# Splitting layer two's evacuation over two engines, one residual step, an early pass over banks 0 and 1, and GpSimd for one group's low halves

## The chip, the core and the metric

The kernel runs on one NeuronCore of one Trainium2 chip. A core has TensorE (PE: matmuls, with weight loads shown as PEld), VectorE (DVE), ScalarE (ACT), GpSimd (POOL) and SyncE (SP, which here only issues DMAs). The metric is the device time of the whole program in microseconds; lower is better. All arrays of a batch of 32 images go through one launch.

## The reference, cut to what matters

```
h  = concat(patches(x) @ W.T + b, txt)                 # (32, 196 + 77, 192)
h  = h + attention(layernorm(h))                       # 12 heads of 16, a bias by bucket of distance, softmax, projection
h  = h + ffn(layernorm(h))
ffn(x): h = kan_layer(x, w1)  (192 -> 512);  h = kan_layer(h, w2)  (512 -> 192)
kan_layer(x, w): basis = cubic B-spline basis of x with 16 control points;  einsum('ndk,odk->no', basis, w)
```

Each image has 273 tokens. The two KAN layers are most of the matrix work: 192·16 and 512·16 rows of contraction. The kernel keeps basis and weights as pairs of f16 numbers (a high and a low half) and forms high·high + high·low + low·high, so that the result has f32-like accuracy.

## The kernel before, in words

Everything is on one core, and the loop runs over images. One round of the loop works on three images at once: it does the attention of image i, the patch embedding and q, k, v of image i + 1, and the spline feed-forward (`back`) of image i - 1; the residual of image i - 2 (`res`) opens the round. The five engines have separate instruction streams that meet only at semaphores. The order inside a round is a table, `PLACE` (from line 357): for each engine and kind of step the places in that engine's stream. The rounds at the start and the end of the batch are ordered by a planner, `plan_body`, from the costs in `tasks`.

**The feed-forward.** Layer one has 24 blocks of 128 rows of contraction, done as 12 "slots" of two blocks. A slot is a basis tile that DVE writes (one of four buffers, L1195), and PE multiplies it into four PSUM banks, `pf[0..3]`, one for each 128 hidden channels (L850): step `half k` is the first block of slot k (12 matmuls), step `slot 0,k` is the second (12). Then ACT copies the four banks to `x2` (`hidden 0..3`, L1005). The spline's pieces for the next layer are worked out from `x2` in groups: `prep g` is a chain of 11 DVE steps d0 to d10 and 16 ACT steps a0 to a15. Steps a8 to a11 are the indices (L991) and a12 to a15 the high halves of four value tiles (L997); `low g,0..3` (L1174) subtracts each high half from the f32 value to give the low half. Group 0 is the input of layer one, groups 1 and 2 are the two halves of `x2`. Layer two has 32 slots (`slot 1,k` and `slot 2,k`, 18 matmuls each, L860 and L864) that add into `pf[0]` and `pf[1]`. `ffn_out` (ACT, L1013) copies these two banks to SBUF, three `res` steps transpose them on PE (L878, L880) into `pf[2]` and `pf[3]` in turn, and DVE adds each to `hres` (L1208), which SP sends out. The third `res` reuses the bank of the first and so waits for DVE's first add. POOL makes `hres` from `hA` (`keep`, L1268), the next `hA` (`hb`, L1261) and the root of the layer norm (L1253).

**The attention.** `pair w` (PE, L765; L768 for the two single tiles) makes scores for two tiles in `ps[0]` and `ps[1]`, `bias w` on DVE is six additions of masks (L1087) and two maxima (L1098), `scores u` on ACT is the exponential (L938), `pT u` is a transposition of three blocks on PE (L778) and its copy on ACT (L949), and `pv` (L791, L800) multiplies by v. `pair w` must wait until ACT has read both banks, and `pT u` on PE until ACT has copied the transposition before it. `tok` (L724) is the patch embedding, and it uses `pf[2]` and `pf[3]`, so it waits for `hidden 3`. `qs` (L1072) is a small product on DVE.

**What sets the order around the change.** On PE the round before opens `res 0, res 1, res 2, pair 0, half 0, slot 0,0`. The four `hidden` steps all wait for the last matmul of slot 0,11, and `prep 1` waits for `hidden 1`. On DVE the four `low 0` steps are the last of the round.

## Time and profile before

| | |
|---|---|
| three runs | 4312.05 us median, 4311.85 to 4315.04 |
| the profiled execution | 4298.22 us, its span 4296.4 us |
| PE busy | 3973.0 us, 92% of the span |
| weight loads (PEld) | 3056.9 us, 71% |
| DVE busy | 3227.4 us, 75% |
| ACT busy | 2030.3 us, 47% |
| POOL busy | 151.1 us, 4% |
| mean granted TensorE clock | 0.949 of full speed |
| `low` on DVE (L1174) | 384 times 764 ns |

The clock is the share of TensorE's full speed (2.4 GHz) that the chip granted: it is either 1.00 or 0.5 (1.2 GHz), and a stretch with both shows a value between. A matmul is pipelined, so consecutive matmuls overlap in the timeline: a group's start-to-start distance is what it costs. "[1.72 <-ACT x L1013]" behind a row means that the engine sat idle for 1.72 us before it, until ACT's instruction of line 1013 on `x` released it.

### The profile page before, as it was taken

What the parts mean: (1) busy time and instruction counts of PE and PEld (TensorE: products, weight loads), DVE (VectorE), ACT (ScalarE), POOL (GpSimd) and SP (SyncE); (2) the same over time, 40 slices, a digit from 0 to 9 for tenths busy, and PEclk for the clock granted to TensorE, in tenths of its full rate; (3) what the DMA queues carried; (4) which work ended last, traced back from release to release, by engine and by line L of the source; (5) the groups of instructions that cost most, each with busy time, mean ns of one, the idle gap of its engine ahead of it and who ended that gap; (6) DMA issues with size and microseconds to landing.
All of it is one profiled execution on the core that took longest, in us unless ns stands there. A gap on an engine that the chain in (4) does not pass through costs nothing. (4 is left out here: it accounts for less than half of the span.)

```text
span 4296.4 us, 114197 instructions
## 1 busy us (share of the span) xinstructions
PE 3973.0 (92%) x42464; PEld 3056.9 (71%) x42464; DVE 3227.4 (75%) x7785; ACT 2030.3 (47%) x4869; POOL 151.1 (4%) x133
## 2 busy tenths in 40 slices
PE   4799999999999999999999999999999999999997
PEld 2576777776777777777777777777777777777776
DVE  5677778877778777778877778877778777778875
ACT  3554444554444544444554444554444554445542
POOL 0000000000000000000000000000000000000000
PEclk6699999999999999999999999999999999999998
DMA  3000000000000000000000000000000000000000
GB/s 151 1 7 10 10 4 10 10 7 10 10 4 10 10 7 10 10 4 10 10 7 10 10 4 10 10 7 10 10 4 10 10 7 10 10 4 10 4 2 5
DMA packets 18667, 49.63 MB, mean 12 GB/s; under 512 B 1818, under 2 KB 13552, under 8 KB 17872
## 3 DMA queue, kind: packets, MB, share of 16 engines
q1 hardware_dynamic: 18128, 42.11, 2.9%
q8 instruction: 379, 6.21, 0.6%
q14 instruction: 160, 1.31, 0.1%
HBM read 35.39 MB, written 6.71 MB: 10 GB/s over the span
## 5 line engine op out<-in xcount | busy, mean ns | idle before, releaser
L850 PE MATMUL pf<-basis,w_sb 128*128 128x273 f16 x9216 | 1255.8, 290 | 13.8 <-DVE basis L1195 12.3
L860 PE MATMUL pf<-basis,w_sb 128*64 128x273 f16 x16384 | 1165.5, 286 | 16.0 <-DVE basis L1200 16.0
L850 PEld LDWEIGHTS pf<-basis,w_sb 128*128 128x128 f16 x9216 | 890.1, 99 | 341.1 <-issue 90.9
L860 PEld LDWEIGHTS pf<-basis,w_sb 128*64 128x64 f16 x16384 | 914.1, 109 | 152.6 <-issue 47.1
L1087 DVE SCALAR_TENSOR_TENSOR ps<-masks,ps 128x176 f32<-128x176 f16 (+1 forms) x1536 | 491.2, 388 | 503.0 <-PE ps L765 499.9
L949 ACT ACTIVATE pT_sb<-pt 91x384 f32<-91x384 f32 (+1 forms) x832 | 396.7, 477 | 973.1 <-PE pt L778 963.8
L1200 DVE SCALAR_TENSOR_TENSOR basis<-idx,val 128x546 f32<-128x546 f16 x1024 | 705.7, 722 | 64.6 <-PE pf L864 55.9
L938 ACT ACTIVATE probs<-ps,nmax 128x273 f32<-128x273 f32 (+1 forms) x832 | 397.5, 481 | 724.8 <-DVE nmax L1098 506.9
L778 PE MATMUL pt<-ident,probs 128*91 128x128 f32 (+1 forms) x2496 | 448.3, 290 | 66.5 <-ACT pT_sb L949 62.0
L778 PEld LDWEIGHTS pt<-ident,probs 128*91 128x91 f32 (+1 forms) x2496 | 318.4, 164 | 203.2 <-issue 172.0
L765 PE MATMUL ps<-kx,q 32*128 32x277 f32 x1536 | 301.6, 470 | 58.1 <-ACT probs L938 57.0
L1098 DVE TENSOR_REDUCE nmax<-ps 128x1 f32<-128x273 f32 (+1 forms) x832 | 328.6, 432 | 2.2
L724 PE MATMUL pf<-tokw_sb,x_sb 128*91 128x192 f32 (+1 forms) x1152 | 253.6, 381 | 59.0 <-DVE h_sb L1033 27.6
L1174 DVE TENSOR_TENSOR val<-vtmp,val 128x546 f16<-128x546 f32 x384 | 280.2, 764 | 30.5 <-ACT val L997 27.6
L864 PE MATMUL pf<-basis,w_sb 128*64 128x273 f16 x2048 | 298.9, 285 | 0.0
L997 ACT ACTIVATE val<-vtmp 128x546 f16<-128x546 f32 x384 | 293.3, 809 | 3.9 <-DVE vtmp L1166 2.0
L991 ACT ACTIVATE idx<-x 128x546 f16<-128x546 f32 x384 | 229.3, 647 | 116.1 <-DVE basis L1200 116.1
L724 PEld LDWEIGHTS pf<-tokw_sb,x_sb 128*91 128x91 f32 (+1 forms) x1152 | 185.7, 167 | 105.8 <-DVE h_sb L1033 27.9
L791 PE MATMUL po<-pT_sb,v 91*32 91x128 f32 x4608 | 234.0, 289 | 10.6 <-ACT oT L955 8.9
L1087 DVE SCALAR_TENSOR_TENSOR ps<-ident,ps 128x128 f32<-128x128 f32 x768 | 236.3, 353 | 0.0
L765 PEld LDWEIGHTS ps<-kx,q 32*128 32x128 f32 x1536 | 121.8, 194 | 131.0 <-ACT probs L938 71.5
L1195 DVE SCALAR_TENSOR_TENSOR basis<-idx,val 128x273 f32<-128x273 f16 x512 | 193.0, 436 | 22.5 <-PE pf L850 22.2
(111 smaller groups left out, 3704.6 us busy)
## 6 DMA issues: line engine op xcount, KB each, us to landing
x_sb<-xT SPq DMA_DIRECT2D x32, 588.0 KB, 3.7
w_sb<-w SPq DMA_DIRECT2D x2, 6144.0 KB, 26.6
out<-hres SPq DMA_DIRECT2D x32, 204.8 KB
h_sb<-txt SPq DMA_DIRECT2D x32, 57.8 KB
tokw_sb<-tok_w SPq DMA_DIRECT2D x1, 576.0 KB
wqkv_sb<-wqkv SPq DMA_DIRECT2D x1, 432.0 KB
masks<-mask_in SPq DMA_DIRECT2D x1, 160.0 KB
wproj_sb<-wproj SPq DMA_DIRECT2D x1, 144.0 KB
```

The lines of the kernel that those rows point to most:

```text
L724: mm = nc.tensor.matmul(tok_ps[t % 2][0:n, :], x_sb[:, c, TT * t:TT * t + n], tokw_sb[:, c, :], start=(c == 0), stop=(c == KP - 1))
L765: mm = nc.tensor.matmul(bank[:, 0:NX], q[rows, half, par, i0:i0 + P], kx[rows, half, :], start=True, stop=True)
L778: mm = nc.tensor.transpose(pt[0:TT, P * jb:P * jb + m], probs[0:m, u % S_BUF, cols(jb)], ident[0:m, 0:m])
L850: mm = nc.tensor.matmul(pf[b][:, 0:N], w, x, start=(c == 0 and n_ == 0), stop=(c == 23 and n_ == 2))
L860: nc.tensor.matmul(pf[m][side, 0:N], w[:, side], x, start=first_mm, stop=last_mm)
L864: mm = nc.tensor.matmul(pf[1][64 * half:64 * half + 64, 0:N], w2_16[:, c, 2 * P:2 * P + 64], e[:, N * half:N * half + N, LO], start=False, ...
L938: act(probs[0:m, u % S_BUF, :], ps[u % 2][0:m, 0:N], ACT.Exp, bias=nmax[0:m, u % S_BUF:u % S_BUF + 1], accum_out=rsum[0:m, sum_at(u):sum_a ...
L949: act(pT[:, u % PT_BUF, :].rearrange("p (b i) -> p b i", b=3)[:, :, 0:m], pt[0:TT, 0:3 * P].rearrange("p (b i) -> p b i", b=3)[:, :, 0:m], ...
L997: act(val16[:, g % 2, m, :, HI], vtmp[:, m, :], ACT.Copy).then_inc(s_ca, 1)
L1087: ve.scalar_tensor_tensor(s[:, j0:j0 + w], near, s[:, N + 2 - n:N + 3 - n], s[:, j0:j0 + w], ALU.mult, ALU.add).then_inc(s_fix, 1)
L1098: ve.tensor_reduce(nmax[0:m, u % S_BUF:u % S_BUF + 1], ps[u % 2][0:m, 0:N], AX_X, ALU.max, negate=True).then_inc(s_max, 1)
L1200: op = ve.scalar_tensor_tensor(basis[:, n % E_BUF, :], idx[:, st, m, :], IDX0 + k // 4, val[:, st, m, :], ALU.is_equal, ALU.mult)
```

## The change

Four edits, and a new order.

1. `ffn_out` is split: ACT copies `pf[0]` and DVE copies `pf[1]`, each with a semaphore of its own.
2. `res` is one step on PE: the six matmuls write two thirds into `pf[2]` and one third into `pf[3]`, with no wait in between; DVE adds in two steps (384 and 192 columns). The first `half` waits for these adds only before it writes bank 2.
3. For the last four slots of layer one (`EARLY` = 8 to 11) the work is cut by bank and not by block: steps `early 8..11` do both blocks for banks 0 and 1, steps `slot 0,8..11` do both blocks for banks 2 and 3 afterwards. `hidden 0` and `hidden 1` wait for the last `early`, `hidden 2` and `3` for the last slot.
4. `low 0,0..3` run on GpSimd, a `tensor_tensor` each on the same tiles.

`PLACE` is another table for all engines, the zT jobs come ahead of the v jobs, and the planner's hop is 0.16 in place of 0.1. The number of matmuls is the same.

```diff
-HOP = 0.1
+HOP = 0.16
+EARLY = 8
...
-RING = [(kind, t) for kind, n in (("rT", 2), ("proj", NT), ("q", 2), ("k", 2), ("v", NT), ("zT", NT)) for t in range(n)]
+RING = [(kind, t) for kind, n in (("rT", 2), ("proj", NT), ("q", 2), ("k", 2), ("zT", NT), ("v", NT)) for t in range(n)]
...
             if o in ("a1", "d2"):
-                last = ("dve", ("low", (g - 1) % 3, 3))
+                last = ("dve" if g != 1 else "pool", ("low", (g - 1) % 3, 3))
                 first = [before(*last) if g == 1 else last]
             add(e, ("prep", g, o), 0.56 if e == "act" else 0.41 if o in ("d0", "d2") else 0.68,
                 0.66 if e == "act" else 0.46 if o in ("d0", "d2") else 0.73, *first,
                 *[(name[x[0]], ("prep", g, x)) for x in needs])
         for o in range(4):
-            add("dve", ("low", g, o), 0.66, 0.73, ("act", ("prep", g, f"a{12 + o}")))
+            add("dve" if g else "pool", ("low", g, o), 0.66 if g else 1.35, 0.73 if g else 1.4,
+                ("act", ("prep", g, f"a{12 + o}")))
...
-                if g == 0:
-                    first = [before("act", ("ffn_out", 0)), ("dve", ("res", NT - 1))] if k == 0 else []
-                    add("pe", ("half", k), 1.45, 1.5, ("dve", ("slot", g, k)), *first)
-                add("pe", ("slot", g, k), 1.45 if g == 0 else 1.09, 1.5 if g == 0 else 1.2, ("dve", ("slot", g, k)),
-                    ("pe", ("half", k)) if g == 0 else None,
-                    ("act", ("hidden", 1)) if g == 1 and k == 0 else None)
+                if g == 0 and k < EARLY:
+                    first = [before("act", ("ffn_out", 0)), before("dve", ("ffn_out", 1)), ("dve", ("res", 1))]
+                    add("pe", ("half", k), 1.45, 1.5, ("dve", ("slot", g, k)), *(first if k == 0 else []))
+                    add("pe", ("slot", g, k), 1.45, 1.5, ("dve", ("slot", g, k)))
+                elif g:
+                    add("pe", ("slot", g, k), 1.09, 1.2, ("dve", ("slot", g, k)),
+                        ("act", ("hidden", 1)) if g == 1 and k == 0 else None)
+                elif k == SLOTS[0] - 1:
+                    for m in range(EARLY, SLOTS[0]):
+                        add("pe", ("early", m), 1.45, 1.5, ("dve", ("slot", g, m)))
+                    for m in range(EARLY, SLOTS[0]):
+                        add("pe", ("slot", g, m), 1.45, 1.5, ("dve", ("slot", g, m)))
         for b in range(HB):
-            add("act", ("hidden", b), 0.46, 0.56, ("pe", ("slot", 0, SLOTS[0] - 1)), before("act", ("prep", 0, "a0")))
-        add("act", ("ffn_out", 0), 0.78, 0.9, ("pe", ("slot", 2, SLOTS[2] - 1)),
-            ("dve", ("prep", 0, "d1")) if has_front else None, ("act", ("prep", 0, "a11")) if has_front else None)
+            add("act", ("hidden", b), 0.46, 0.56, ("pe", ("slot", 0, SLOTS[0] - 1) if b >= 2 else ("early", SLOTS[0] - 1)),
+                before("act", ("prep", 0, "a0")))
+        for e, m in (("act", 0), ("dve", 1)):
+            add(e, ("ffn_out", m), 0.4, 0.5, ("pe", ("slot", 2, SLOTS[2] - 1)),
+                ("dve", ("prep", 0, "d1")) if has_front else None, ("act", ("prep", 0, "a11")) if has_front else None)
...
+        add("pe", ("res", 0), 0.95, 1.05, before("act", ("ffn_out", 0)), before("dve", ("ffn_out", 1)))
+        for n in range(2):
+            add("dve", ("res", n), 0.31 if n else 0.5, 0.36 if n else 0.55, ("pe", ("res", 0)), before("pool", ("keep", 0)))
...
+        "low": (4, 5, 6, 7),
...
-        "half": (4, 6, 9, 13, 17, 22, 25, 31, 35, 38, 43, 46),
...
+        "half": (5, 7, 10, 13, 19, 22, 26, 29),
...
+        "early": (32, 34, 36, 37),
...
-        s_ffn = sem("s_ffn")
+        s_ffn = [sem("s_ffn_act"), sem("s_ffn_dve")]
+        s_early = sem("s_early")
...
-                    eng.wait_ge(s_res, i * NT)
+                    eng.wait_ge(s_res, i * 2)
...
-                if kind in ("half", "slot"):
-                    g, k = (0, step[1]) if kind == "half" else step[1:]
+                if kind in ("half", "early", "slot"):
+                    g, k = step[1:] if kind == "slot" else (0, step[1])
                     n = SLOT0[g] + k
                     eng.wait_ge(s_basis, i * NSLOT + n + 1)
                     e = basis16[:, n % E_BUF, :, :]
                     if kind == "half" and k == 0:
-                        wait(eng, s_ffn, i * 2)
-                        wait(eng, s_res, i * NT)
-
-                        eng.wait_ge(s_yTe, (i + 2 if not isinstance(i, int) else min(i + 2, B)) * NT)
+                        for m in range(2):
+                            wait(eng, s_ffn[m], i)
                     if g == 1 and k == 0:
                         eng.wait_ge(s_hid, i * HB + 2)
-                    for half in ((0,) if kind == "half" else (1,) if g == 0 else (0, 1)):
+                    halves, blocks = (0, 1), range(HB)
+                    if kind == "half" or g == 0 and k < EARLY:
+                        halves = (0,) if kind == "half" else (1,)
+                    elif g == 0:
+                        blocks = (0, 1) if kind == "early" else (2, 3)
+                    for half in halves:
                         hi, lo = (e[:, N * half:N * half + N, x] for x in (HI, LO))
                         if g == 0:
                             c = 2 * k + half
-                            for b in range(HB):
+                            for b in blocks:
+                                if kind == "half" and k == 0 and b == 2:
+                                    wait(eng, s_res, i * 2)
+                                    eng.wait_ge(s_yTe, (i + 2 if not isinstance(i, int) else min(i + 2, B)) * NT)
...
+                    elif kind == "early" and k == SLOTS[0] - 1:
+                        mm.then_inc(s_early, 1)
                 elif kind == "res":
-                    t = step[1]
-                    eng.wait_ge(s_ffn, i * 2 + 2)
+                    for m in range(2):
+                        eng.wait_ge(s_ffn[m], i + 1)
                     eng.wait_ge(s_hid, i * HB + HB)
-                    if t == 0 and not (isinstance(i, int) and i + 2 >= B):
+                    if not (isinstance(i, int) and i + 2 >= B):
                         eng.wait_ge(s_yTe, (i + 3) * NT)
-                    if t == 2:
-                        eng.wait_ge(s_res, i * NT + 1)
-                    dst = pf[2 + t % 2]
-                    nc.tensor.matmul(dst[0:TT, 0:P], yf[:, 0, cols(t)], ident[:, :], start=True, stop=True)
-
-                    mm = nc.tensor.matmul(dst[0:TT, P:C], yf[:, 1, cols(t)], sel[:, :], start=True, stop=True)
+                    for t in range(NT):
+                        dst, at = pf[2 + t // 2], C * (t % 2)
+                        nc.tensor.matmul(dst[0:TT, at:at + P], yf[:, 0, cols(t)], ident[:, :], start=True, stop=True)
+                        mm = nc.tensor.matmul(dst[0:TT, at + P:at + C], yf[:, 1, cols(t)], sel[:, :], start=True, stop=True)
...
-                        wait(eng, s_rT, (i - 1) * NT)
+                        wait(eng, s_rT, i - 1)
...
-                    if b == 0:
+                    if b == 2:
                         eng.wait_ge(s_slot, i * NSLOT + SLOTS[0])
-
+                    elif b == 0:
+                        eng.wait_ge(s_early, i + 1)
...
-                    for m in range(2):
-                        act(yf[:, m, :], pf[m][:, 0:N], ACT.Copy, scale=wback[:, 1:2]).then_inc(s_ffn, 1)
+                    act(yf[:, 0, :], pf[0][:, 0:N], ACT.Copy, scale=wback[:, 1:2]).then_inc(s_ffn[0], 1)
...
+                elif kind == "ffn_out":
+                    eng.wait_ge(s_slot, (i + 1) * NSLOT)
+                    if not (isinstance(i, int) and i + 1 >= B):
+                        eng.wait_ge(s_cd, (i + 1) * 3 * N_CD + 2)
+                        eng.wait_ge(s_ca, (i + 1) * 3 * N_CA + 12)
+                    ve.tensor_scalar(yf[:, 1, :], pf[1][:, 0:N], wback[:, 1:2], None, ALU.mult).then_inc(s_ffn[1], 1)
                 elif kind == "res":
-                    t = step[1]
-                    eng.wait_ge(s_rT, i * NT + t + 1)
-                    if t == 0:
-                        eng.wait_ge(s_keep, i + 1)
-                    ve.tensor_tensor(hres[:, t, :], pf[2 + t % 2][0:TT, 0:C], hres[:, t, :],
-                                     ALU.add).then_inc(s_res, 1)
+                    eng.wait_ge(s_rT, i + 1)
+                    eng.wait_ge(s_keep, i + 1)
+                    if step[1] == 0:
+                        ve.tensor_tensor(hres[:, 0:2, :], pf[2][0:TT, 0:2 * C].rearrange("p (t c) -> p t c", t=2),
+                                         hres[:, 0:2, :], ALU.add).then_inc(s_res, 1)
+                    else:
+                        ve.tensor_tensor(hres[:, 2, :], pf[3][0:TT, 0:C], hres[:, 2, :], ALU.add).then_inc(s_res, 1)
...
+                if step[0] == "low":
+                    _, g, o = step
+                    m = VAL_AT[o]
+                    eng.wait_ge(s_ca, (i * 3 + g) * N_CA + 13 + o)
+                    gp.tensor_tensor(val16[:, g % 2, m, :, LO], vtmp[:, m, :], val16[:, g % 2, m, :, HI],
+                                     ALU.subtract).then_inc(s_cp, 1)
+                    return
```

**The order at the start of a round, on PE.** Before, the residual's matmuls (`pf<-ident,x`, `pf<-sel,x`) come first, then the first pair of score tiles (`ps<-kx,q`) and then layer one (`pf<-basis,w_sb`):

```order
L880 MATMUL pf<-sel,x 91x64
L876 ISA
L878 MATMUL pf<-ident,x 91x128
L880 MATMUL pf<-sel,x 91x64
L570 ISA x3
L765 MATMUL ps<-kx,q 128x277 x2
L832 ISA
L570 REGISTER_ALU
L850 MATMUL pf<-basis,w_sb 128x273 x24
```

Now the first pair comes ahead of the residual (`ps<-kx,q` at the top), after the loop's own instructions:

```order
L669 UNCONDITIONAL_BRANCH
L669 BRANCH_PREFETCH_HINT
L669 ISA
L583 ISA x2
L778 MATMUL ps<-kx,q 128x277 x2
L893 ISA
L895 ISA
L898 MATMUL pf<-ident,x 91x128
```

and between the residual's last matmul and layer one stand two transpositions (`pt<-ident,probs`) and the second pair:

```order
L899 MATMUL pf<-sel,x 91x64
L786 ISA
L791 MATMUL pt<-ident,probs 91x128 x3
L769 REGISTER_ALU
L778 MATMUL ps<-kx,q 128x277 x2
L791 MATMUL pt<-ident,probs 91x128 x3
L845 ISA
L869 MATMUL pf<-basis,w_sb 128x273 x6
```

So the wait for the evacuation has pair 0 beside it, and the first layer-one matmul stands behind two transpositions that need the first exponentials of the round.

**The order at the end of layer one, on PE.** Before, the rows up to the first patch embedding are these (91x102 is the transposition of a single tile, and the last row is the wait of `tok 0`):

```order
L850 MATMUL pf<-basis,w_sb 128x273 x12
L773 REGISTER_ALU
L778 MATMUL pt<-ident,probs 91x128 x3
L756 REGISTER_ALU
L765 MATMUL ps<-kx,q 128x277 x2
L778 MATMUL pt<-ident,probs 91x102 x3
L719 ISA
```

Now, from the last of the four groups of 12 for banks 2 and 3 (slot 0,11) to the first patch embedding (`pf<-tokw_sb,x_sb`):

```order
L869 MATMUL pf<-basis,w_sb 128x273 x12
L769 REGISTER_ALU
L778 MATMUL ps<-kx,q 128x277 x2
L804 MATMUL po<-pT_sb,v 32x128 x9
L786 REGISTER_ALU
L791 MATMUL pt<-ident,probs 91x128 x3
L732 ISA
L583 REGISTER_ALU
L737 MATMUL pf<-tokw_sb,x_sb 91x192 x6
```

A value product (`po<-pT_sb,v`) has come in between the last layer-one matmuls and the patch embedding. Ahead of this piece, between the last early pass and slot 0,11, stand single pair 6, a value product, pair 7, four transpositions and the four groups for banks 2 and 3.

**The order on POOL.** In the loop, the low halves follow the two roots (`rstd`):

```order
L1287 TENSOR_TENSOR hA<-h_sb,projb_sb 91x576
L1278 REGISTER_ALU
L1279 TENSOR_TENSOR rstd<-rstd,small 91x3 x2
L1294 ISA
L1295 TENSOR_TENSOR val<-vtmp,val 128x546
L1294 REGISTER_ALU
L1295 TENSOR_TENSOR val<-vtmp,val 128x546
```

Four such subtractions end POOL's round; nothing of POOL's stood there before.

## Rows read from the trace of the kernel before

**Rows 1.** Stretches: us, PE, PEld, DVE, ACT, POOL busy, granted clock, DMA share, GB/s

```profile
323.50:4066.80 3743.30, 3554.50 (x38483) 2743.18 (x38483) 2867.78 (x7019) 1792.29 (x4379) 135.97 (x116) 0.97 0.03 8
2260.40:2272.40 12.00, 9.50 (x63) 6.43 (x62) 8.26 (x23) 3.19 (x9) 2.07 (x2) 0.86 0.07 20
2389.20:2401.20 12.00, 9.48 (x75) 6.95 (x74) 9.75 (x28) 3.19 (x9) 2.06 (x2) 1.00 0.08 20
2518.10:2530.10 12.00, 11.05 (x61) 7.17 (x62) 6.73 (x21) 1.63 (x5) 2.06 (x2) 0.72 0.09 25
2313.50:2333.50 20.00, 15.96 (x149) 11.00 (x149) 16.36 (x35) 17.13 (x39) 0.00 (x0) 0.91 0.10 31
```

**Rows 2.** Waits of PE from 323.5 to 4066.8 us: total us, times, longest

```profile
PE pf L878 <- ACT x L1013: 49.8, 29, 3.4
PE ps L765 <- ACT probs L938: 49.1, 58, 1.5
PE pt L778 <- ACT pT_sb L949: 39.3, 87, 0.9
PE pf L878 <- DVE hres L1208: 23.8, 29, 0.9
PE pf L724 <- ACT x L1005: 14.5, 29, 0.6
PE po L791 <- ACT oT L955: 8.9, 29, 0.3
```

**Rows 3.** Timeline of PE at a round's start: start us, us, instruction, idle before

```profile
2390.93 0.45 PE L878 MATMUL pf<-ident,x 128*91 128x128 f32 x2 [1.72 <-ACT x L1013]
2392.68 0.46 PE L878 MATMUL pf<-ident,x 128*91 128x128 f32 x2 [0.78 <-DVE hres L1208]
2393.20 0.74 PE L765 MATMUL ps<-kx,q 32*128 32x277 f32 x4
2393.96 4.57 PE L850 MATMUL pf<-basis,w_sb 128*128 128x273 f16 x36
```

**Rows 4.** Timelines of ACT and DVE at a round's start

```profile
2387.81 2.13 ACT L997 ACTIVATE val<-vtmp 128x546 f16<-128x546 f32 x3
2389.81 0.84 ACT L1013 ACTIVATE x<-pf,wback 128x273 f32<-128x273 f32 x2
...
2264.01 0.78 DVE L1195 SCALAR_TENSOR_TENSOR basis<-idx,val 128x273 f32<-128x273 f16 x2
```

**Rows 5.** Groups of POOL: busy us, mean ns of one, idle before

```profile
L1253 POOL TENSOR_TENSOR rstd<-rstd,small 91x3 f32<-91x3 f32 x64 | 84.4, 1319 | 3036.5 <-DVE rstd L1050 3036.5
L1261 POOL TENSOR_TENSOR hA<-h_sb,projb_sb 91x576 f32<-91x576 f32 x32 | 45.1, 1409 | 18.3 <-POOL hres L1268 9.2 <-issue 9.0
```

**Rows 6.** Timelines of DVE and POOL, a DVE product beside a POOL copy

```profile
168.70 0.78 DVE L1072 TENSOR_TENSOR qs<-q,small 96x102 f32<-96x102 f32 x1 [0.90 <-ACT q L904]
170.12 0.26 DVE L1072 TENSOR_TENSOR qs<-q,small 96x102 f32<-96x102 f32 x1 [0.65 <-ACT q L904]
...
168.70 0.66 POOL L1268 COPY hres<-hA 91x576 f32<-91x576 f32 x1
```

**Rows 7.** Timelines of DVE, ACT and PE: pieces of attention, preparation and embedding

```profile
2271.97 1.28 DVE L1087 SCALAR_TENSOR_TENSOR ps<-masks,ps 128x176 f32<-128x176 f16 x4 [3.09 <-PE ps L765]
...
2274.15 0.49 ACT L938 ACTIVATE probs<-ps,nmax 128x273 f32<-128x273 f32 x1 [4.54 <-DVE nmax L1098]
2275.35 0.49 ACT L949 ACTIVATE pT_sb<-pt 91x384 f32<-91x384 f32 x1 [0.63 <-PE pt L778]
...
2324.58 1.74 ACT L991 ACTIVATE idx<-x 128x546 f16<-128x546 f32 x3
...
2274.75 0.49 PE L778 MATMUL pt<-ident,probs 128*91 128x128 f32 x3
...
2282.46 0.86 PE L791 MATMUL po<-pT_sb,v 91*32 91x128 f32 x18
...
2325.20 2.11 PE L724 MATMUL pf<-tokw_sb,x_sb 128*91 128x192 f32 x12
```

**Rows 8.** Timeline of PE in the last image, between layers one and two

```profile
4251.51 2.04 PE L860 MATMUL pf<-basis,w_sb 128*64 128x273 f16 x16 [14.49 <-DVE basis L1200]
```

91 lines of the change are left out of this document (44 added, 47 removed).

## The prediction

> **What bounds the kernel now.** I read the stretches first. In the loop's 29 rounds (323.5 to 4066.8 us, 129.1 us a round) PE is busy for 3554.5 of 3743.3 us, at a granted clock of 0.97 [rows 1]. So PE is the bound, and what can be won is of two kinds: its 189 us of idle time, 6.5 us a round, and the time it works at 1.2 GHz, 0.03 of 3743 or 112 us, 3.9 us a round. DVE has 875 us to spare in the loop.
>
> Then the waits of PE in those 29 rounds [rows 2]. Two places take nearly all of it. At the round's start PE waits for ACT's `ffn_out` and for DVE's first residual add: 49.8 + 23.8 = 73.6 us, 2.5 a round. Behind layer one it waits for exponentials, copies of transpositions, `hidden 3` and the copy of `po`: 49.1 + 39.3 + 14.5 + 8.9 = 111.8 us, 3.9 a round.
>
> The clock falls behind the same two places: 0.91 over the 20 us from the end of layer one, which is 1.8 us lost, and over 12 us from the start of three consecutive rounds 0.86, 1.00 and 0.72, which is 1.7, 0 and 3.4 us [rows 1]. The total of 3.9 less 1.8 leaves 2.1 for the start, the three starts have 1.7 on average; I take 2.0. In both places the long idle time came first, the low clock after it.
>
> **Part 1: behind layer one (edit 3).** Before, four copies of banks wait for the last layer-one matmul, and ACT must do these, the preparation of group 1 and the attention's exponentials at once, while PE has only attention and embedding, which wait for the exponentials. The change starts `hidden 0` and `1`, and with them the preparation, when the last early pass is done. On PE there follow four groups of 12 matmuls (4.57 us for 36, so 1.5 each [rows 3]), two pairs (0.7 each), a value product (0.8) and four transpositions (0.4 to 0.5), some 9.7 us in which the chain d0 to d7 and a0 to a7 runs. I followed it piece by piece with the lengths in [rows 7] (ACT 0.55 a piece; DVE 2.2 from the start of a pair's masks to its first exponential). The exponentials that the pairs wait for in these 9.7 us come 0.1 to 0.6 us before PE needs them, so PE has no wait there, but little margin.
>
> Then, counted from the end of slot 0,11, ACT's queue is `hidden 2, 3` (1.1 us with the hand-over), a8 to a11 (4 x 0.55 = 2.2), a12 (0.7, three in 2.13 [rows 4]), a transposition's copy (0.4), an exponential (0.5), a13 to a15 (2.1) and the exponential for which pair 9 waits (0.5): 7.5 us. PE has pair 8 (0.7), a value product (0.8), a transposition (0.4), two embeddings (2.0 each), the single tile's product (0.6) and a transposition (0.4) before pair 9: 6.9 us. PE waits 0.6 there, and by the same count 0.15 ahead of the second transposition. For hand-overs that I don't see I add 0.45: 1.2 us stay of 3.9, so 2.7 go. DVE's chain ends some 2 us before slot 1,0 is wanted, so it is not next; what is next is ACT.
>
> With that, the idle time ahead of the low clock is gone too. In the rest of the round PE works as densely on the same kinds of matmul, at 1.00. I take 0.1 us as what stays of the 1.8: 1.7 go.
>
> **Part 2: the round's start (edits 1, 2 and 4).** T is the end of the last layer-two matmul, 2390.93 - 1.72 = 2389.21, and layer one starts at 2393.96, T + 4.75, with the residual and pair 0 done [rows 3]. `ffn_out` starts 0.6 late because ACT finishes the third high half first (2389.81 [rows 4]); the new table keeps that place, so ACT's copy (0.84 for two, so 0.45) ends at T + 1.1, and DVE's at T + 0.5. Pair 0 (0.7) hides most of it: the residual starts at T + 1.15 and has no wait inside. DVE does the masks of pair 0 from T + 0.8, so the first exponential starts at T + 3.0 to 3.2, and transposition 0, pair 1 and transposition 1 run from T + 3.7 to T + 5.3, with 1.5 us idle ahead. That wait is new.
>
> Then layer one needs the basis of slot 0, and it needs all four low halves from POOL. The trace has no such operation there. The nearest row is POOL's addition of 91x576 f32, 1409 ns; by length 546/576 that is 1.34. From below it is bounded by the copy of the same size, 0.66 [rows 6]; from above by that addition and the shortest tile's whole cost together, 1.41 + 1.32 = 2.7 [rows 5]. I take 1.34, the row with the same kind of operation. The first starts at T - 0.6, when the first of the high halves is done (2387.81 + 0.8 [rows 4]); the fourth ends at T + 4.8; the slot's two basis operations take 0.8 [rows 4]; with the hand-over layer one starts at T + 6.0. By then PE has done transposition, pair and transposition more than before, 1.5 us of work: 4.75 + 1.5 = 6.25 against 6.0, a gain of 0.2. At 0.66 PE's own chain to T + 5.3 binds, and the gain is 0.9; at 2.7 the fourth ends at T + 10.2 and the loss is 5.2.
>
> The stretch with only small f32 matmuls, with idle time between, grows from 4.75 to 6.0 us, so I let the low clock there cost 2.5 where it cost 2.0: a loss of 0.5. It could also go (a gain of 2.0), since each single wait is no longer than before; the highest cost seen is 3.4.
>
> Beside POOL's work there is DVE's. A `qs` product of 0.26 us took 0.78 beside a POOL copy, and ended with it [rows 6]. In the new order `qs 1` stands on DVE ahead of pair 0's masks, in the middle of the lows. If it waits for one of them, the masks start 0.3 to 0.5 later, which T + 6.0 mostly covers, since the fourth low binds. The Trainium skill, SBUF — State Buffer, "Who interferes with whom", says that whichever of the two engines starts first holds the shared pair for the whole instruction; the row agrees. By the page a wait for one low is all; it gives no rule for four in a row.
>
> **Part 3: the rest.** POOL has its four lows and three older steps of 0.7 to 1.4 us in 129, so the 0.77 x 4 us taken from DVE are free, and worth nothing, since DVE wasn't the bound. SP issues the same DMAs. The output leaves after two adds in place of three; POOL's copy of `hA` waits for it, with 80 us to spare. The z and v jobs change places in a stretch where PE has no wait now.
>
> In the last image nothing covers the gap between the layers, 14.49 us [rows 8]. Four groups for banks 2 and 3 now lie in it: 4 x 1.5 = 6.0 us less. The last residual ends 0.5 earlier. The first 320 us I take as unchanged, 5 us either way.
>
> **The sum.** 2.7 + 1.7 + 0.2 - 0.5 = 4.1 us a round, x 29 = 119; with 6.5 at the end 125. The profiled execution took 4298.2 us and would take 4173; the median of the runs shown is 13.8 us above it, so the forecast is 4312 - 125 = 4187 us.
>
> **The rivals.**
>
> A, the low clock behind layer one stays, and half of the stall comes back in other rows (the margins of 0.1 to 0.6 us fail, as six semaphore waits in a row may). For it: the same stretch lost its clock with every wait under 1.5 us. Against it: PE's work there is 11 us with 1 idle, not 5 us with 3. A round gains 1.3 + 0.2 - 0.5 = 1.0, in all 29 + 6 = 35, up to 76 if only the clock stays (2.4 x 29 + 6): 4236 to 4277.
>
> B, slower: a low half on POOL takes 2.7 us, the upper bound. Layer one then starts 5.2 later than counted before, and each start has the full low clock (3.4 against 2.0): 5.2 + 1.4 against 2.7 + 1.7 behind layer one, a loss of 2.2 a round, 64 in all, less 6.5 at the end: 4370. It decides from about 2.3 us a low, where 4 x (2.3 - 1.34) = 3.8 eats the 4.1. For it: POOL's shortest tile costs 1.3 us, so its lengths don't follow the elements, and the tiles are mixed f16 and f32. Against it: the addition has two inputs too and costs 1.41 in all. The Trainium skill, GPSIMD Engine Reference, "Elementwise — side-by-side cycle accounting", gives about 2.6 cycles an element at 1.2 GHz for two inputs; an estimate by it is 1.2 us, which speaks against B. No run here shows this operation.
>
> C, better: the low clock goes at the start as well, and POOL is quick (the 0.9). For it: one start in three has clock 1.00 now. A round gains 2.7 + 1.7 + 0.9 + 2.0 = 7.3 at best, about 6.3 with only the clock: 183 + 6: 4123.
>
> D, nothing: B in part, a low of about 2.3 us: 4312.
>
> **How the numbers follow.** Forecast 0.54 (its own range 4150 to 4225), A 0.20, C 0.13, B 0.09, D 0.04. From 4125 to 4262 lie the forecast, the better half of A and part of C; outside are B, D and the ends, about 0.2. A measurement of this kernel tells 0.2% (9 us) from no change. Faster by more: 0.54 + 0.20 + 0.13 = 0.87; within: 0.04; slower: 0.09.
>
> **What would show it.** Behind layer one: PE's waits for exponentials, copies and `hidden 3` of about 1.2 us a round in place of 3.9, the largest ahead of pair 9, and a clock of 1.00 over the 20 us. At the start: the wait for ACT's `ffn_out` under 0.6 us, none for DVE's add, a new one of about 1.5 us at the first transposition, released by an exponential, and about 0.5 ahead of layer one, released by the basis, behind POOL's lows of 1.3 to 1.4 us; a clock like before or a little lower. In the last image a gap of 8.5 us. The forecast is wrong if a low takes over 2 us, if `qs` holds DVE for more than one of them, or if the clock behind layer one stays near 0.91.

## The result and the profile after

The changed kernel takes **4107.82 us** (median of 4 runs, 4103.94 to 4113.44); the kernel before took 4313.11 beside it (4 runs). The ratio is 0.9525, 95% interval 0.9508 to 0.9541. The forecast was 4187, range 4125 to 4262: faster, as forecast, but by 205 us and not by 125. On the two profiled executions the gain is 4298.2 - 4104.6 = 193.6 us; the other 12 us are that the profiled execution of before lay 15 us under its median, that of after 3 under its own. Those 15 us go with the clock too: of all executions of before here, those with a mean granted clock of 0.949 took 4296 to 4299 us, those with 0.940 to 0.944 took 4309 to 4317.

The stretches first, as in [rows 1]: the loop, three consecutive starts of a round (12 us each), and 20 us up to the first layer-two matmul. Columns: stretch, its length, busy us of PE, PEld, DVE, ACT and POOL, granted clock, DMA share, GB/s.

```profile
318.00:3900.00 3582.00, 3511.37 (x38593) 2688.63 (x38592) 2833.06 (x6935) 1799.15 (x4360) 297.95 (x237) 0.99 0.03 9
2159.20:2171.20 12.00, 10.27 (x54) 6.80 (x55) 10.32 (x29) 4.97 (x14) 6.94 (x6) 0.72 0.09 25
2283.90:2295.90 12.00, 10.11 (x77) 7.42 (x78) 10.87 (x31) 4.97 (x14) 6.95 (x6) 1.00 0.08 25
2405.90:2417.90 12.00, 10.49 (x57) 7.12 (x58) 11.06 (x30) 4.93 (x14) 6.92 (x6) 0.72 0.09 25
2325.00:2345.00 20.00, 19.52 (x194) 14.47 (x192) 16.71 (x36) 16.86 (x38) 0.00 (x0) 1.00 0.01 2
```

PE is now busy 98% of the loop; of 6.5 us of idle time a round 2.4 stay (3582.00 - 3511.37 = 70.6 us). The stretch behind layer one went from 15.96 to 19.52 us of work in 20, and its clock from 0.91 to 1.00. The starts still show both clocks. Over the loop's 29 rounds, before had lost 3.4 or 1.7 us of full-speed time at 19 of 29 starts (14 times 3.4, 5 times 1.7), and 1.7 or 3.4 behind layer one in all 29; after has no low clock behind layer one in any of the 29, and 12 low starts (8 and 4). The round that follows the loop has a low start in both (so the 20 and 13 of 30 in the expectations below), and a low clock behind layer one in both, 10.2 and 6.8 us lost. Below, a start is called low when the clock fell in it and clean when it didn't; all counts are of 29, from the profiled execution of each kernel.

Then the waits of PE in the loop (to compare with [rows 2]): total us, times, longest.

```profile
PE pf L898 <- ACT x L1032: 21.6, 28, 0.8
PE pt L791 <- ACT probs L957: 19.1, 27, 1.6
PE ps L778 <- ACT probs L957: 9.8, 29, 0.3
PE pf L898 <- issue: 7.8, 16, 0.6
```

Of 111.8 us behind layer one 9.8 are left, all ahead of pair 9. The rows for copies of transpositions, for `hidden 3` (L1025 now) and for the copy of `po` are gone. At the start there were 73.6 us; there are 48.5 now (21.6 + 19.1 + 7.8), 19.1 of them in the new wait ahead of transposition 0.

A start on PE (T, the end of layer two, is 2283.90 here; compare [rows 3]):

```profile
2283.83 0.74 PE L778 MATMUL ps<-kx,q 32*128 32x277 f32 x4
2285.33 0.45 PE L898 MATMUL pf<-ident,x 128*91 128x128 f32 x2 [0.77 <-ACT x L1032]
...
2287.84 0.56 PE L791 MATMUL pt<-ident,probs 128*91 128x128 f32 x3 [0.92 <-ACT probs L957]
2288.34 0.74 PE L778 MATMUL ps<-kx,q 32*128 32x277 f32 x4
2289.16 0.54 PE L791 MATMUL pt<-ident,probs 128*91 128x128 f32 x3
2289.78 0.41 PE L869 MATMUL pf<-basis,w_sb 128*128 128x273 f16 x2
...
2343.34 0.74 PE L778 MATMUL ps<-kx,q 32*128 32x277 f32 x4 [0.34 <-ACT probs L957]
```

Layer one starts at T + 5.9, after a transposition, a pair and a transposition that before had still to do. The last row is pair 9, with the one wait that is left behind layer one. The same start on the other engines (compare [rows 4]):

```profile
2283.51 5.27 POOL L1295 TENSOR_TENSOR val<-vtmp,val 128x546 f16<-128x546 f32 x4 [19.67 <-ACT val L1016]
2284.04 0.50 DVE L1227 TENSOR_SCALAR x<-pf,wback 128x273 f32<-128x273 f32 x1 [1.61 <-PE pf L883]
2284.45 0.53 DVE L1091 TENSOR_TENSOR qs<-q,small 96x102 f32<-96x102 f32 x1
2285.03 1.28 DVE L1106 SCALAR_TENSOR_TENSOR ps<-masks,ps 128x176 f32<-128x176 f16 x4
2287.21 0.49 ACT L957 ACTIVATE probs<-ps,nmax 128x273 f32<-128x273 f32 x1 [1.42 <-DVE nmax L1117]
2288.92 1.50 DVE L1214 SCALAR_TENSOR_TENSOR basis<-idx,val 128x273 f32<-128x273 f16 x4 [0.67 <-POOL val L1295]
```

POOL's four lows run without a gap to T + 4.9, and DVE's basis waits 0.67 us for the last. `qs` takes 0.53 us in place of 0.26: it waits for one low, no more. Last, the price of a low (busy us, mean ns of one, idle before), the first residual matmul of several rounds, and the start of layer two in the last image, where [rows 8] had a gap of 14.49 (the rows are of after; those of before follow):

```profile
L1295 POOL TENSOR_TENSOR val<-vtmp,val 128x546 f16<-128x546 f32 x128 | 170.2, 1365 | 616.8 <-ACT val L1016 616.8
...
320.00 0.46 PE L898 MATMUL pf<-ident,x 128*91 128x128 f32 x2
...
1302.21 0.45 PE L898 MATMUL pf<-ident,x 128*91 128x128 f32 x2 [0.77 <-ACT x L1032]
...
1424.20 0.45 PE L898 MATMUL pf<-ident,x 128*91 128x128 f32 x2 [0.77 <-ACT x L1032]
1548.60 0.45 PE L898 MATMUL pf<-ident,x 128*91 128x128 f32 x2 [0.77 <-ACT x L1032]
...
3882.44 0.46 PE L898 MATMUL pf<-ident,x 128*91 128x128 f32 x2 [1.23 <-ACT x L1032]
...
4057.82 2.04 PE L879 MATMUL pf<-basis,w_sb 128*64 128x273 f16 x16 [8.86 <-DVE basis L1219]
```

The same row of before, in its first round of the loop, in the round behind that of [rows 3], and 29 rounds on from the first:

```profile
324.56 0.45 PE L878 MATMUL pf<-ident,x 128*91 128x128 f32 x2 [3.41 <-ACT x L1013]
...
2518.20 0.45 PE L878 MATMUL pf<-ident,x 128*91 128x128 f32 x2 [1.65 <-ACT x L1013]
...
4067.70 0.46 PE L878 MATMUL pf<-ident,x 128*91 128x128 f32 x2 [1.48 <-ACT x L1013]
```

So a round takes (4067.70 - 324.56) / 29 = 129.07 us before and (3882.44 - 320.00) / 29 = 122.84 after: 6.23 less, 180.7 us in 29 rounds. The other 13 us lie outside the loop: 4.6 ahead of it, 5.1 in the round that follows it, 3.3 at the end.

The same distances give the price of the low clock. With a start at 1.00 a round takes 121.97 us after (the mean of 17; the one from 1302.21 took 121.99), and 127.34 before (the mean of 10; the one from 2390.93 took 127.27), where 1.71 us are still lost behind layer one. The round from 1424.20 to 1548.60 had a start that lost 3.41 us of full-speed time, and took 124.40: it cost 2.4 us. One that lost 1.71 took 123.3: 1.35. So a us of lost full-speed time is not a us of the round.

### The profile page after: what moved, and what is told of

The parts are those of the page before. It is cut to its first block and busy times, and to the rows that moved or that the text cites. A ratio compares the mean times of both kernels' runs of the same rounds, so it can differ in the third digit from the quotient of the medians.

```text
span 4102.8 us, 114077 instructions
## 1 busy us (share of the span) xinstructions
PE 3907.7 (95%) x42464; PEld 2984.9 (73%) x42464; DVE 3176.3 (77%) x7657; ACT 2032.6 (50%) x4837; POOL 325.1 (8%) x261
## 5 line engine op out<-in xcount | busy, mean ns | idle before, releaser
L869 PE MATMUL pf<-basis,w_sb 128*128 128x273 f16 x9216 | 1225.1, 288 | 20.1 <-DVE basis L1214 18.7
L879 PEld LDWEIGHTS pf<-basis,w_sb 128*64 128x64 f16 x16384 | 893.6, 109 | 182.3 <-issue 53.0
L791 PE MATMUL pt<-ident,probs 128*91 128x128 f32 (+1 forms) x2496 | 456.6, 293 | 45.2 <-ACT probs L957 21.1
L1279 POOL TENSOR_TENSOR rstd<-rstd,small 91x3 f32<-91x3 f32 x64 | 84.6, 1322 | 2930.8 <-DVE rstd L1069 2930.8
L1214 DVE SCALAR_TENSOR_TENSOR basis<-idx,val 128x273 f32<-128x273 f16 x512 | 216.7, 478 | 116.0 <-PE pf L869 86.3
L1016 ACT ACTIVATE val<-vtmp 128x546 f16<-128x546 f32 x384 | 284.5, 810 | 5.5 <-DVE vtmp L1187 4.1
L737 PE MATMUL pf<-tokw_sb,x_sb 128*91 128x192 f32 (+1 forms) x1152 | 211.1, 335 | 41.6 <-DVE h_sb L1052 26.5
L1214 DVE SCALAR_TENSOR_TENSOR basis<-idx,small,val 128x273 f32<-128x273 f16 x256 | 117.2, 500 | 168.2 <-PE pf L869 167.7
L804 PE MATMUL po<-pT_sb,v 91*32 91x128 f32 x4608 | 224.9, 282 | 0.6 <-ACT pT_sb L968 0.6
L1295 POOL TENSOR_TENSOR val<-vtmp,val 128x546 f16<-128x546 f32 x128 | 170.2, 1365 | 616.8 <-ACT val L1016 616.8
```

Source lines behind the costliest of these rows:

```text
L791: mm = nc.tensor.transpose(pt[0:TT, P * jb:P * jb + m], probs[0:m, u % S_BUF, cols(jb)], ident[0:m, 0:m])
L869: mm = nc.tensor.matmul(pf[b][:, 0:N], w, x, start=(c == 0 and n_ == 0), stop=(c == 23 and n_ == 2))
L879: nc.tensor.matmul(pf[m][side, 0:N], w[:, side], x, start=first_mm, stop=last_mm)
L1016: act(val16[:, g % 2, m, :, HI], vtmp[:, m, :], ACT.Copy).then_inc(s_ca, 1)
L1214: op = ve.scalar_tensor_tensor(basis[:, n % E_BUF, N * half:N * half + N], idx[:, st, m, at], scal, val[:, st, m, at], ALU.is_equal, ALU.mult)
```

## The experiments

Ratios are to the kernel before, run beside them. "Fillers" are f16 matmuls of 273 columns into the bank of the transpositions, never read; they keep PE at work where it would wait.

**1. The changed kernel again, and its two halves.** `after0` is the changed kernel. `start_only` has edits 1, 2 and 4 and the new opening of a round, without the early pass and in the order of before from pair 2 on; `mid_only` has the early pass and its order, with the round opened as before (residual first, lows on DVE, both copies on ACT; the residual stays one step).

```diff
# start_only, against after
-EARLY = 8
+EARLY = 12
...
-                    elif b == 0:
-                        eng.wait_ge(s_early, i + 1)
...
# mid_only, against after
-            add("dve" if g else "pool", ("low", g, o), ...
+            add("dve", ("low", g, o), 0.66, 0.73,
...
-        for e, m in (("act", 0), ("dve", 1)):
+        for e, m in (("act", 0), ("act", 1)):
```

> The changed kernel itself, as the yardstick of this group: 4108 us, ratio to the kernel before 0.9525. Both theories expect the same.

Measured: 4109.51 us, ratio 0.9541 [0.9525, 0.9557], the same as the first time.

> Edits 1, 2 and 4 and the new order at a round's start alone; layer one's last slots are cut by block again (no early pass), with the order of the kernel before from pair 2 on. Theory 1 (the gain behind layer one and the gain at the start are separate sums): the stall of 3.9 us and the lost 1.8 us of clock behind layer one stay in every round; the start gains 0.3 us of stretch and some 0.8 us of clock, so 1.1 x 29 + 0.5: 35 us less than before, 4278 (4262 to 4290), start low in about 13 of 30 rounds. Theory 2 (the clock at the start is low or not by where the round falls, so it depends on the round's length, 128 us here and 123 in the changed kernel): the number of rounds with a low clock at the start is that of the kernel before, 20 of 30, and the time is 4305.

Measured: **4326.81**, ratio 1.0047 [1.0030, 1.0063]: slower than before by half a per cent, and expected by neither theory (4278 and 4305). Two consecutive starts (columns as above):

```profile
2275.50:2287.50 12.00, 10.46 (x57) 6.87 (x56) 9.92 (x28) 4.92 (x14) 6.92 (x6) 0.72 0.09 25
2405.20:2417.20 12.00, 10.46 (x57) 6.86 (x56) 10.16 (x28) 4.90 (x14) 6.89 (x6) 0.72 0.08 25
```

All 29 starts of the loop lose 3.41 us, and every round loses 1.71 behind layer one. Its rounds take 129.70, all but the last within 0.1 us of each other. No single wait of PE in the loop is longer than 1.8 us (from 330 to 3880 us, 28 starts):

```profile
PE ps L713 <- ACT probs L892: 45.7, 54, 1.5
...
PE pf L833 <- DVE x L1160: 1.8, 1, 1.8
```

> Edit 3 and its order alone (the residual stays one step on PE); low halves of group 0 on DVE, both copies of layer two's banks on ACT, and PE and DVE open the round in the order of the kernel before. Theory 1: behind layer one PE loses 0.4 us and no clock, as in the changed kernel, and in the last image the gap is 6 us shorter; the start is that of before less one wait for DVE (0.8): 5.3 + 0.8 = 6.1 a round, less or more by the clock at the start: 29 x 5.8 + 6 = 175 less, 4138 (4120 to 4155), start low in about 20 of 30 rounds. Theory 2: as many low starts as the changed kernel, 13 of 30, since the round is as long: 4115.

Measured: 4192.10, ratio 0.9734 [0.9718, 0.9750]. Neither theory (4138 and 4115) expected that. No low clock behind layer one, but 3.41 us lost at every start but the first (28 of 29). Its waits of PE from 330 to 3880 us:

```profile
PE pf L833 <- ACT x L968: 53.2, 28, 1.9
PE pt L726 <- ACT probs L892: 30.2, 29, 1.0
PE pf L804 <- DVE basis L1150: 26.6, 28, 1.0
PE ps L713 <- ACT probs L892: 9.3, 28, 0.3
```

The last row is the same 0.3 us ahead of pair 9 as in the changed kernel, so the early pass with its order takes the stall and the low clock behind layer one away without the new opening. No run has that order without the early pass, so the two are not told apart. The start of `mid_only` is worse than that of before: 53.2 + 30.2 + 26.6 = 110 us of waits where before has 73.6, and more low starts. Its gain of 114.6 us is therefore a lower bound for the early pass and its order. Each half alone got the worst of the clock at the start, in all rounds or all but one, where before has 19 of 29 and after 12. That pointed at the clock as what I had misjudged.

**2. Fillers at the start.** `fill` is the changed kernel with three fillers ahead of the residual and seven behind it; `start_fill` puts the same into `start_only`, `mid_fill` puts 14 ahead of the residual of `mid_only`, `before_fill` puts 14 ahead of the first residual step of before and 6 ahead of its third.

```diff
# fill, against after, ahead of the residual
+                    if not isinstance(i, int):
+                        for _ in range(3):
+                            nc.tensor.matmul(pt[:, 0:N], w1_16[:, 0, 0:P], masks[:, 0, 0:N], start=True, stop=True)
                     for m in range(2):
                         eng.wait_ge(s_ffn[m], i + 1)
```

> The changed kernel, and in the 29 rounds of the loop 3 extra f16 matmuls of 273 columns ahead of the residual and 7 behind it, on constants, into a free PSUM bank: 0.4 and 0.9 us of work laid into PE's two idle times at the round's start (0.8 and 0.9 us). Their result is never read. Theory 1 (the clock at the start follows how much PE does there): the low clock at the start goes in most rounds (at most 4 of 30 left), and the time falls by up to 1.2 x 29 = 35 us: 4075 to 4095. Theory 2 (it follows where the round falls): about 13 of 30 rounds stay low and the time stays at 4108, or rises by up to 10.

Measured: 4082.98, ratio 0.9482 [0.9467, 0.9498], 26.5 us under `after0`, faster than both kernels, as theory 1 had it. The loop, and one start:

```profile
318.00:3900.00 3582.00, 3537.91 (x39089) 2713.01 (x39087) 2847.24 (x6970) 1805.49 (x4384) 300.33 (x238) 1.00 0.03 9
2272.00:2284.00 12.00, 10.92 (x93) 8.03 (x90) 10.41 (x29) 5.79 (x15) 7.34 (x6) 1.00 0.08 23
```

None of the 29 starts is low (the next, behind the loop and without fillers, loses 1.71 us). The 12 low starts of the changed kernel by the prices above (8 of 2.4 and 4 of 1.35) are 25 us: the low clock at the start costs it 0.9 us a round. Nothing else moved: a round of `fill` takes 121.99 on average, one of the changed kernel with a clean start 121.97.

> start_only with the same filling of PE's idle time at the round's start as in fill (3 and 7 matmuls of f16 in the loop's rounds, results never read). start_only lost 3.41 us of clock at every start where the changed kernel lost 1.2 on average. Theory 1 (the low clock needs the sparse stretch at the start; how often it comes depends on the round as well): the filling takes all 29 away, 29 x 3.4 = 99 us less than start_only: 4228 (4215 to 4245), with the low clock behind layer one (1.7 a round) unchanged. Theory 2 (the low clock of start_only has its cause behind layer one and comes back at a fixed distance from there): the starts stay low, 4320.

Measured: 4255.15, ratio 0.9878 [0.9858, 0.9897]; 27 of 29 starts are at 1.00, the low clock behind layer one is in every round. The clock did what theory 1 had, but the time lies above its range (4215 to 4245): 72 us came off and not 99, because a start that lost 3.41 us had cost 129.70 - 126.9 = 2.8 us and not 3.4.

> mid_only with 14 f16 matmuls of 273 columns (1.7 us) ahead of the residual in the loop's rounds, on constants, into a free bank, results never read; so the wait for the two copies on ACT is filled. Theory 1: the low clock at the start, 3.41 us in each of 28 rounds of mid_only, goes: 95 us less, 4097 (4085 to 4115), and then the whole gain behind layer one can be read without the clock at the start. Theory 2 (one wait of PE ahead of layer one for the basis, 0.9 us, is enough): low in some 13 rounds, 4150.

Measured: 4147.07, ratio 0.9626 [0.9607, 0.9646]; no low clock in the loop; the two waits of the opening stay (30.2 and 27.5 us). Theory 1 had 4085 to 4115; the time is that of theory 2, but not for its reason, since no start is low. Its rounds take 124.5 where those of `mid_only` with a low start take 126.3, so only 1.8 came back for 3.41 us lost.

> The kernel before with filler matmuls alone: 14 ahead of the first residual step and 6 ahead of the third, where PE waits 1.7 and 0.8 us (f16, 273 columns, into the transpositions' bank, never read). Theory (thin work at the start is what brings the low clock there, and behind layer one the stall brings it): no low clock at the start, the low clock behind layer one stays in every round, and the gain is the start's share, 20 rounds of 2 to 2.7 us: 4309 - 50 = 4259, 0.988. Rival (the clock is one account over the round, so help at the start also clears the stretch behind layer one): clock 1.00 throughout, another 1.8 x 29 = 52 off, 4207.

Measured: 4258.58, ratio 0.9911 [0.9885, 0.9938]: about 40 us less than before beside it (4298.48), where the theory had 50. A start, and 20 us behind layer one:

```profile
2237.50:2249.50 12.00, 11.03 (x90) 8.37 (x90) 9.19 (x28) 2.26 (x7) 2.07 (x2) 1.00 0.09 25
...
2290.00:2310.00 20.00, 17.27 (x171) 12.44 (x173) 17.67 (x38) 16.08 (x37) 0.00 (x0) 0.91 0.10 32
```

Only the first start of the loop is low (1.71 us lost); behind layer one the low clock stays in 20 of 29 rounds, where it was in all. So the fillers worked where they stood, and the rival (one account over the round, 4207) falls, though not entirely: 9 rounds behind layer one were cleared too. These 9 take 126.6 us and the 14 that lose 1.71 there 127.7, so behind layer one 1.71 us lost cost 1.1. The opening alone is read best from like rounds, with a clean start and 1.71 us lost behind layer one: 127.34 in before and 126.9 in `start_fill` (20 rounds), 0.5 a round. The two filled kernels can't be compared by their ratios (0.9878 and 0.9911): the intervals overlap, and `start_fill` has the low clock behind layer one in 9 rounds more.

**3. The price of each piece of the opening.** All on top of `fill`, except `low_split`. `low_split` moves `low 0,0` to DVE and puts it and `qs 1` ahead of DVE's `ffn_out`; `low_dve_fill` moves all four lows to DVE; `ffn_act_fill` gives both copies back to ACT.

```diff
# low_split; low_dve_fill drops the condition altogether
-            add("dve" if g else "pool", ("low", g, o), ...
+            mine = g or o == 0
+            add("dve" if mine else "pool", ("low", g, o), ...
...
# ffn_act_fill
-        for e, m in (("act", 0), ("dve", 1)):
+        for e, m in (("act", 0), ("act", 1)):
```

> The changed kernel with the first of the four low halves on DVE ahead of its copy of bank 1, the other three on POOL, and qs 1 ahead of both. Theory 1 (POOL's fourth low binds the start, at T + 4.9): layer one starts 0.5 us earlier, at T + 5.3 or 5.4, bound by PE's own transpositions: 29 x 0.5 = 15 us less, 4094, and the clock at the start moves it by 10 more either way (4080 to 4105). Theory 2 (DVE's queue at the start binds, the masks behind the copy): no change or slower, 4108 to 4120.

Measured: 4098.65, ratio 0.9518 [0.9500, 0.9537], theory 1 (4080 to 4105); 11 of 29 starts low. Layer one starts at T + 5.45 in place of 5.9, and a round with a clean start takes 121.55 in place of 121.97.

> The changed kernel with the filler (4082.98), and all four low 0 halves on DVE again, between ffn_out and qs, ahead of the masks of pair 0. It prices edit 4 alone, with the clock held. DVE takes 0.66 to 0.76 a low. Theory 1 (the lows delay pair 0's masks, and then the first exponential): the exponential comes 4 x 0.7 - 0.5 (qs no longer waits) - 0.5 = about 1.8 later, transposition 0 as well, and layer one, which no longer waits for GpSimd, starts 0.5 to 1.2 later than now: 0.9 x 29 = 26, 4109. Theory 2 (GpSimd's lows with the fourth at T + 4.9 are what binds, so DVE's do no worse): 4083, within 6.

Measured: 4117.22, ratio 0.9576 [0.9555, 0.9597], theory 1, with more lost than its 4109. A start (T is 2290.40), PE and then DVE:

```profile
2295.95 0.56 PE L726 MATMUL pt<-ident,probs 128*91 128x128 f32 x3 [1.05 <-ACT probs L898]
...
2297.64 2.62 PE L804 MATMUL pf<-basis,w_sb 128*128 128x273 f16 x20
...
2291.85 1.41 DVE L1134 TENSOR_TENSOR val<-vtmp,val 128x546 f16<-128x546 f32 x2
2293.15 1.27 DVE L1047 SCALAR_TENSOR_TENSOR ps<-masks,ps 128x176 f32<-128x176 f16 x4
```

Two of the four lows stand behind `qs` and right ahead of the masks. DVE's masks start at T + 2.75, where they start at T + 1.1 with the lows on POOL, and layer one at T + 7.2. Rounds with a clean start take 123.33, 1.4 more than the 121.95 of the next run. Against this order of DVE edit 4 is worth 30 to 34 us (4117.2 less the next run's 4087.1, measured beside it, or less 4083.0, measured apart), with a low of POOL at 1.34 us and one of DVE at 0.77. Whether the lows on DVE behind pair 0's masks would cost less was not run.

> The changed kernel with the filler (4082.98), and both copies of layer two's output on ACT again, in a row as before. It prices the split of the copies alone, with the clock held at 1.00. Theory: the residual starts 0.4 us later, but transposition 0 waits for the first exponential and layer one for the fourth low half on GpSimd, so nothing is lost: 4083, with PE's wait ahead of the residual about 0.4 longer (1.2 a round) and the one ahead of transposition 0 about 0.3 shorter. Rival (the split is worth its 0.4 us, since ACT's masks and exponentials are delayed as well): 4083 + 0.4 x 29 = 4095.

Measured: 4087.09, ratio 0.9499 [0.9479, 0.9519]; `fill` had 0.9482. The wait for the copies is 0.8 us a round (24.1 us in all; `fill` has 10.0 on that row and 13.0 on the next of the same place), so it didn't grow by the expected 0.4; almost none stands ahead of transposition 0 in either. Rounds with a clean start take 121.95 to 122.0 in both. Within what can be measured, edit 1 alone is worth nothing with the clock held. Edit 2 has no run of its own.

**4. Why only some starts are low.** All starts of the changed kernel look alike, so I changed the length of a round and left the start alone: 6, 12 or 24 fillers inside the dense part of layer one (`shift_half`, `shift`, `shift_twice`), or 12 in layer two, three slots ahead of the end (`shift_late`). They were meant to take 0.75, 1.5 and 3.0 us; rounds with a clean start grew from 121.97 to 122.68, 123.37 and 124.76, so 0.7, 1.4 and 2.8, and to 123.35 in `shift_late`.

```diff
# shift, against after
+                    if kind == "half" and k == 1 and not isinstance(i, int):
+                        eng.wait_ge(s_ptc, (i + 1) * ATT_TILES + 2)
+                        for _ in range(12):
+                            nc.tensor.matmul(pt[:, 0:N], w1_16[:, 0, 0:P], masks[:, 0, 0:N], start=True, stop=True)
```

> The changed kernel with 12 extra f16 matmuls (1.5 us) in the dense part of layer one in each of the loop's rounds, on constants, results never read; the round's start is untouched, the round is 1.5 us longer. Theory 1 (only the work at the start matters): 11 to 16 of 30 starts low as in the changed kernel, and 29 x 1.46 = 42 us more: 4150 (4145 to 4158). Theory 2 (the same start is low or not by the round's length): another number of low starts, near none or near all, so 4112 or 4190.

Measured: 4175.88, ratio 0.9692 [0.9673, 0.9712], 20 of 29 starts low. Theory 1 (4150) falls; theory 2 is right that the number changes, but it is neither near none nor near all.

> The changed kernel with 6 filler matmuls (f16, 273 columns, never read) inside the dense part of layer one, 0.75 us, half of what the run with 12 had; the start of a round is untouched. The run without had the low clock at 13 of 30 starts, the one with 12 fillers at 21 or 22 of 29. Theory R (with a thin start given, the length of the round decides at how many starts the clock falls): another number again, somewhere from 5 to 25, and the time 4109.5 + 0.75 x 29 = 4131 plus or minus 2 us for each start more or less than 13. Rival S (it is only a threshold on how thin the start is, and 13 against 21 was chance): 13 to 21 starts in any of these runs and 4131 to 4145.

Measured: 4135.33, ratio 0.9591 [0.9575, 0.9607], 16 of 29 starts low. Six consecutive starts:

```profile
1924.00:1936.00 12.00, 10.07 (x86) 7.16 (x81) 9.66 (x27) 7.29 (x18) 7.34 (x6) 0.86 0.07 22
2049.00:2061.00 12.00, 10.26 (x68) 6.78 (x63) 9.77 (x28) 6.35 (x16) 7.34 (x6) 0.73 0.07 22
2174.00:2186.00 12.00, 10.09 (x92) 7.39 (x89) 9.67 (x27) 6.78 (x17) 7.36 (x6) 1.00 0.07 22
2296.00:2308.00 12.00, 10.19 (x87) 7.27 (x82) 9.75 (x27) 7.30 (x18) 7.03 (x6) 0.86 0.07 22
2421.00:2433.00 12.00, 10.28 (x70) 6.82 (x65) 9.66 (x28) 6.48 (x16) 7.34 (x6) 0.74 0.07 22
2546.00:2558.00 12.00, 10.09 (x93) 7.40 (x88) 9.73 (x27) 6.88 (x17) 7.36 (x6) 1.00 0.08 22
```

Half, full, none, and again. This is no chance: two low starts and then one or two clean ones, through the whole loop (rival S falls, though its number holds). The kernel before has an order of this kind as well: from the loop's third round on its starts lose 0, 1.7, 0, 3.4, 3.4 and 3.4 us, four times over, and then 0, 1.7 and 0. So what looked like one clean start in three in [rows 1] was part of a pattern of six rounds that its trace holds.

> As the run before, with 24 fillers, 3.0 us. Theory R: the number of low starts depends on the length without going up steadily with it (from 5 to all 29), and the time is 4109.5 + 3.0 x 29 = 4196 plus 2 us for each start over 13, 4180 to 4230. Rival T (the longer a round, the more starts fall, by the work done between two starts): 27 to 29 of 29 starts and about 4226. Rival S: 13 to 21, 4196 to 4212.

Measured: 4195.67, ratio 0.9730 [0.9713, 0.9746], 14 of 29 starts low, over long parts every second one. So the number does not grow with the length (rival T falls): 12, 16, 20 and 14 for 0, 0.7, 1.4 and 2.8 us. The same program differs from one execution to the next too (`after0` has 14 where after has 12), so of these only the 20 stands clear of the others. The times say the same: above `fill`'s 4083 and the length added, `shift` has 52 us, `shift_half` and `shift_twice` have 32 each.

> The changed kernel with the 12 fillers (1.5 us) in layer two, three slots ahead of the round's end, in place of inside layer one. The length of the round is that of the run with 12 in layer one (4175.88, 21 to 22 low starts). Theory R: the same number within 3, and 4176 within 8. Rival U (what PE does just ahead of the start decides, and dense work there protects it): fewer low starts, 13 or under, and 4109.5 + 1.5 x 29 = 4153 or under.

Measured: 4189.25 median, ratio 0.9692 [0.9628, 0.9756], but single executions from 4147.0 to 4205.0. In the profiled one (4187.6) five of the first seven starts are clean, and from then on 22 in a row are low, 24 of 29 in all. Rival U (dense work just ahead protects the start) falls, since these starts have 1.4 us more of it. Theory R's time is missed as well: all four executions lie outside its 4168 to 4184. That executions of one program differ by 58 us, the price of 20 starts (a low start costs 126.3 - 123.35 = 2.9 us here), was expected by no theory. So the length of the round alone doesn't give the number.

Two runs share one thing: where only low starts follow each other, the rounds settle on one length. In `shift_late` they grow from 125.97 to 126.3 us and stay there; in `mid_only`, another program, whose rounds with a filled start take 124.5 and not 123.35, they take 126.3 too. It looks as if the low starts fell in or out of step with something that the program doesn't set. That is a guess; no run here controls it.

**5. A faster version.** `best` is `low_split` with fillers (3 and 6), and on ACT `scores 16` goes ahead of piece a15 of group 1.

> The changed kernel with three additions: low 0,0 moves from GpSimd to DVE and qs 1 and it come ahead of DVE's ffn_out copy; three filler matmuls (f16, 273 columns, into the transpositions' bank, never read) ahead of the residual and six behind it; on ACT scores 16 comes ahead of piece a15 of group 1. With the filler alone the kernel took 4082.98. Theory (the four lows on GpSimd hold the start of layer one, and ACT's order holds pair 9): layer one starts 0.5 us earlier a round as in the run with one low on DVE, and the wait of 0.34 ahead of pair 9 goes: 0.8 x 29 = 23, 4060. Rival (the start stretch is hidden by the filler and what DVE does more costs as much): 4083. If the low clock comes back at the start in a third of the rounds: 4083 - 23 + 25 = 4085, with granted clock under 1.00 in the loop.

Measured: **4071.95**, ratio 0.9466 [0.9446, 0.9486], between the theory's 4060 and the rival's 4083. Its waits of PE in the loop:

```profile
PE pf L837 <- issue: 14.1, 28, 1.0
PE pf L837 <- ACT x L974: 10.0, 29, 1.2
```

The wait ahead of pair 9 is gone; 3 of 29 starts lost 1.71 us. Clean rounds take 121.4 to 122.0, 121.6 on average, 0.4 less than in `fill` and not 0.8; which of the two changes fell short is not known.

## Why the prediction was right or wrong

**What bounds the kernel.** Right: the two places of PE's idle time and of the low clock were where the gain came from.

**Part 1, the early pass: mechanism right, size short.** Forecast 2.7 of idle time and 1.7 of clock, 4.4 a round. Of 3.9 us of waits 0.34 stay (9.8 / 29), not 1.2: 3.5 went. The wait was where it was forecast, ahead of pair 9, but 0.34 and not 0.6; the 0.15 ahead of the second transposition and the 0.45 added for hand-overs that I didn't see are not there. That allowance is the mis-sized term, 0.86 x 29 = 25 us. The clock's loss behind layer one went entirely, in 29 rounds of 29. I had counted a us of lost full-speed time as a us of the round; 24 rounds had lost 1.71 there, worth 1.1 (`before_fill`) to 1.35 (a start), and five had lost 3.41, worth 1.3 more, so 1.3 to 1.6 a round and not 1.7. Together 4.8 to 5.1, where 4.4 was forecast.

**Part 2, the start: order of events right, the clock wrong in sign.** T + 6.0 for layer one (5.9), a low of 1.34 (four in 5.27 us; 1365 ns on average), lows done at T + 4.8 (4.9), `qs` held by one low, a new wait at transposition 0 (0.92 in the start shown, in place of 1.5) and one of DVE for POOL (0.67): all as worked out. The stretch gained 0.5 (`start_fill` against before) to 0.8, not 0.2: the work done ahead of layer one was 1.9 us by start-to-start distances (2287.84 to 2289.78), not 1.5, and 4.75 + 1.9 - 5.9 is 0.8. The waits of PE there fell by 0.9 a round (73.6 - 48.5 = 25.1 us).

The step that failed is "the stretch ... grows from 4.75 to 6.0 us, so I let the low clock there cost 2.5 where it cost 2.0". Before, the average round is 129.07 - 127.34 = 1.7 us longer than one with a clean start; 0.2 of that is the second 1.7 us lost behind layer one in five rounds, so the start's clock cost 1.5. After, it cost 122.84 - 121.97 = 0.9: a gain of 0.6 in place of a loss of 0.5, 33 us. How many starts are low did not follow the length of the thin stretch: after and `start_only` open a round alike, and have 12 and 29. The thin stretch is needed (with fillers at most 3 of 29 starts are low, in seven kernels), but with it in place the number of low starts goes from 11 to all 29 in the runs here. That after got 12 and not 20 or 29 was luck, as far as these runs tell. The effect itself was in front of me, one start of three at 1.00 in [rows 1], and I had it as rival C with 0.13. A fair step would have let the cost go from nothing to a full low start in every round (at 2.4, 29 x 0.9 = 26 us above the 1.5 of before), and have carried that into the range. C's sum was short as well: with only the clock it is 2.7 + 1.7 + 0.2 + 2.0 = 6.6 a round and not 6.3, so 4312 - 191 - 6.5 = 4114 and not 4123. The range's low end, 4125, left both out. Still 4114 isn't 4108; the allowance of part 1 is needed for the rest.

So the difference a round is 3.5 of waits and 1.3 to 1.6 of clock behind layer one, 0.5 to 0.8 of stretch and 0.6 of clock at the start: 5.9 to 6.5, against 6.23 measured. The rounds with a clean start say the same without the clock at the start: 127.34 - 121.97 = 5.4, for 3.5, 1.1 to 1.35 and 0.5 to 0.8.

**Part 3 and the ends.** In the last image the gap is 8.86 us (forecast 8.5). The ends gave 13 and not 6.5: 4.6 of it ahead of the loop, which I had set at nothing with 5 us either way, and 5.1 in the round behind the loop. The last image itself gave only 3.3, though its gap shrank by 5.6; where the other 2.3 went is not known.

**The rivals.** A is out: clock and stall behind layer one both went. B is out: a low takes 1.34, not 2.7, and edit 4 is a gain of some 30 us. C was the nearest case in its time (4123, or 4114 by its own terms), and in part right in its reason: 0.6 of the clock's cost at the start went, though not 2.0, and more went behind layer one. D is out with B.

**What stays open.** What decides which starts are low. The runs show that fillers inside layer one change the number (12 to 14 without, 20 with 12 of them), that it doesn't grow with the length they add, that work just ahead of the start doesn't protect it and that fillers within it do. Why one kernel has 12 low starts and another 20, and why one program ranged over 58 us, is not shown. The Trainium skill, TensorE: Matmul & The Clock Gate, "A second HAM failure mode: psum-queue depth-cycling", tells of a kernel whose clock went up and down because PE idled often and briefly between groups of matmuls. These traces agree as far as that goes: in `start_only` every start is low, and the longest wait of PE in its loop is 1.8 us.

## What to carry to other kernels

When a copy of several accumulators waits for the last matmul, finish two banks first with work that was due anyway; here that, with the order built around it, took 5 us out of a round of 129 at no cost in matmuls. Where PE's clock falls at a thin stretch in only some rounds, don't carry that share over to another kernel: an edit elsewhere in the round can change it (12 fillers inside layer one took it from 12 to 20 of 29), and `start_only`, with 29 of 29, was slower than before until its start was filled. Look at all the rounds and not at three: the pattern is in the trace. Fill the thin stretch with matmuls that nobody reads, where PE waits anyway, and then measure edits against a steady clock.

## What was not expected of the hardware

- 9 to 20 fillers (0.12 us each, so 1.1 to 2.3 us) within the waits of a round's start keep the clock at 1.00 in 26 or more of 29 rounds, in seven kernels; 12 of the same fillers some 3 us earlier don't (`shift_late`, 22 low starts in a row).
- A low stretch that loses 3.41 us of full-speed time costs less than that: 2.4 us in the changed kernel, 2.7 in `shift` and `shift_half`, 2.9 in `shift_late`.
- POOL's subtraction of 128x546 from f32 to f16 takes 1.34 us in a row of four, and one DVE product beside them takes 0.53 in place of 0.26; DVE takes 0.77 for the same subtraction (`low_dve_fill`, 1.41 for two in a row). The estimate by the Trainium skill, GPSIMD Engine Reference, "Elementwise — side-by-side cycle accounting", was 1.2 us; the measurement lies a little above it and refutes rival B.
